# Attention: each row maximum negated as it is taken and one per slot, the row normalisation and the residual handed to GpSimd, the first shift folded into biases, x normalised on ScalarE

## The chip, the cores and the metric

One core of one Trainium2 chip runs the whole program. The metric is the device time of one execution in microseconds, as the median of three runs. The profile is one further execution.

## The reference, cut to what matters

A transformer layer (layer norm with an adaptive scale and shift, attention with 16 heads of width 32, feed forward) is followed by a second layer with two feed-forward sites. Batch 4, 1024 tokens, width 512, all float32. The change touches the first half of the first layer only:

```python
tp = (silu(time_emb) @ Wt + bt)[:, None, :]
shift_msa, scale_msa, gate_msa, shift_mlp, scale_mlp, gate_mlp = split(tp, 6, axis=-1)
h = layernorm(x, g1, be1) * (1.0 + scale_msa) + shift_msa
qkv = (h @ Wqkv + bqkv).reshape(B, L, 3, H, HD)
attn = softmax(einsum('blhd,bmhd->bhlm', q, k) * HD ** -0.5, axis=-1)
out = einsum('bhlm,bmhd->blhd', attn, v).reshape(B, L, D)
x = x + gate_msa * (out @ Wproj + bproj)
```

## The kernel before

The program has three stages: a prologue (conditioning vectors from 12 units of weights, and the attention weights split into high and low halves), attention over 4 batches, and feed forward. Each engine runs its own instruction stream in order, and semaphores tie the streams together. Every float32 product is made of three half-width products of high and low parts.

Attention runs as a software pipeline. A batch is a `window`; three windows run in a hardware loop, and the fourth (`last`) is written out behind it. A window has 16 heads of 8 slots (`h`, `r`). In slot `r` of head `h` TensorE makes two blocks of transposed scores into `s_exp` (L583), ScalarE exponentiates them into `p32` (L743), and GpSimd makes the low part of the pair of blocks, `p_lo` (L810), for seven of the eight pairs; VectorE does the pair 7 (L899). TensorE multiplies the pair of three slots earlier with v (`use_pair`, L603 and L605, 16 matmuls). A ring of four buffers holds the pairs, so the exponentials of slot `r` need the pair `r - 4` to have been used.

The maxima for head `h + 1` are taken meanwhile: TensorE makes scores of 128 rows by 1024 columns into `s_max` (L562), VectorE reduces them (`take_max`, L889). Eight such steps make a head, placed by `SM_AT` with two in slot 0 and none in slot 7. After the eighth, VectorE negates and scales all eight at once (L893), TensorE turns them into a row (`row_of_maxima`, L572, slot 7), and ScalarE copies the row under q (`take_row`, L728, 1 partition by 1024). The exponentials of head `h + 1` need that row.

`empty_pv` (ScalarE, L724) copies each half of a finished head's sums into `raw`, and `normalise` (VectorE) takes the reciprocal of the row sums (L906), adds the high and low halves (L907) and multiplies (L913) into `o_rows`.

Dense work is filled in between by a table (`places`). Head 0 transposes the last batch's attention output (tasks "o"). Heads 1 to 3 hold eight output products (tasks "p", three, three and two), each followed by `residual` on VectorE (L881, L884), with `add_bias` on GpSimd (L796) ahead of it and x moved in and out by DMA. Head 4 transposes the next batch's x (tasks "x"); ScalarE writes each result twice, as float32 into `r32` (L686) and as the high part (L681). Heads 5 to 15 hold 24 tasks "qk" and "v", with 3, 3, 1, 1, 2, 3, 2, 1, 3, 3 and 2 in the heads 5 to 15. A task there spreads over two slots, with half of its product in each. The last window has no tasks from head 4 on. x itself is normalised in place by VectorE (L850) in heads 3 and 4, from the statistics of heads 1 and 2 and a power on GpSimd (L789).

## Time and profile before

| | |
|---|---|
| median of 3 runs | 3048.27 us (3046.27 to 3050.67) |
| profiled execution, its own time | 3050.44 us |
| its span, first to last instruction | 3048.6 us |
| mean granted TensorE clock | 0.932 of full speed |
| PE / DVE / ACT / POOL busy | 2722.6 / 2005.6 / 1080.1 / 1140.7 us |
| first exponential of attention | 208.0 us |
| last exponential of attention | 1594.2 us |

PE is TensorE, PEld its weight loads, DVE VectorE, ACT ScalarE, POOL GpSimd. The busy shares are averages over stages with different limits, so they are read by stage.

### The profile page before, as it was taken

How to read it: one execution, taken by the hardware profiler on the slowest of the kernel's cores; microseconds unless marked ns; L12 is line 12 of the kernel's file. 1: busy time of each engine (PE TensorE's matmuls, PEld its weight loads, DVE VectorE, ACT ScalarE, POOL GpSimd, SP SyncE). 2: the span in 40 equal slices, each digit the busy share in tenths (PEclk: the TensorE clock that was granted, in tenths of full speed). 3: DMA queues.
4: the chain of work that ended last, by engine and by line, in shares of the span. 5: the costliest groups of instructions: out<-in, count | busy, mean ns of one | idle time of the engine just before them, and what ended most of it. 6: DMA issues, size and time to landing. Idle time of an engine off the chain costs nothing. (4 is left out here: it accounts for less than half of the span.)

```text
span 3048.6 us, 52825 instructions
## 1 busy us (share of the span) xinstructions
PE 2722.6 (89%) x19896; PEld 1424.0 (47%) x19896; DVE 2005.6 (66%) x2726; ACT 1080.1 (35%) x1847; POOL 1140.7 (37%) x664
## 2 busy tenths in 40 slices
PE   8588889778988789887776999999999999999997
PEld 6344455444554445544343444444444444444443
DVE  2449888898888888888885746544555336534554
ACT  1234655555555655645452421211122111211111
POOL 0126656666667666766672111100211012100210
PEclk7788989999899989988887999999999999999999
DMA  6021000210012000120003410010001000110001
GB/s 251 2 78 62 17 22 19 88 46 22 17 60 70 24 22 17 52 77 22 22 1 136 148 56 7 35 35 1 8 8 61 3 1 8 35 35 1 8 8 62
DMA packets 48827, 125.47 MB, mean 41 GB/s; under 512 B 9224, under 2 KB 9352, under 8 KB 43164
## 3 DMA queue, kind: packets, MB, share of 16 engines
q1 hardware_dynamic: 48576, 122.02, 12.3%
q8 instruction: 170, 2.79, 0.4%
q14 instruction: 81, 0.66, 0.1%
HBM read 75.70 MB, written 21.05 MB: 32 GB/s over the span
## 5 line engine op out<-in xcount | busy, mean ns | idle before, releaser
L810 POOL TENSOR_TENSOR p_lo<-p 128x1024 f16<-128x1024 f32 x448 | 857.2, 1928 | 578.9 <-ACT p L743 578.3
L743 ACT ACTIVATE p<-s_exp 128x512 f32<-128x512 f32 x1024 | 558.0, 599 | 418.3 <-PE s_exp L583 412.0
L889 DVE TENSOR_REDUCE row_max<-s_max 128x1 f32<-128x1024 f32 x512 | 607.1, 1213 | 106.0 <-PE s_max L562 105.5
L1217 ACT ACTIVATE fr<-hid,cols 128x512 f32<-128x512 f32 x256 | 176.1, 688 | 967.2 <-PE hid L1167 965.4
L1300 DVE CAST a_hi<-fr 128x512 f16<-128x512 f32 x256 | 122.1, 477 | 567.1 <-ACT fr L1217 564.7
L1268 POOL TENSOR_TENSOR frstd<-fvar_eps,minus_half 128x4 f32<-128x4 f32 x25 | 25.6, 1023 | 1077.2 <-DVE fvar_eps L1330 1077.2
L562 PE MATMUL s_max<-k_st,q_st 96*128 96x512 f16 x1024 | 346.0, 423 | 66.7 <-DVE row_max L889 46.9
L1167 PE MATMUL hid<-fh_hi,wf_hi 128*128 128x512 f16 x1024 | 389.2, 380 | 6.6 <-DVE fh_lo L1302 6.6
L1167 PE MATMUL hid<-fh_lo,wf_hi 128*128 128x512 bf16 x1024 | 389.1, 380 | 0.0
L1167 PE MATMUL hid<-fh_hi,wf_lo 128*128 128x512 f16 x1024 | 389.1, 380 | 0.0
L1182 PE MATMUL acc<-wf_hi,a_hi 128*128 128x512 f16 x1024 | 388.1, 379 | 0.0
L1182 PE MATMUL acc<-wf_lo,a_hi 128*128 128x512 bf16 x1024 | 388.1, 379 | 0.0
L1182 PE MATMUL acc<-wf_hi,a_lo 128*128 128x512 f16 x1024 | 388.1, 379 | 0.0
L583 PE MATMUL s_exp<-q_st,k_st 97*128 97x512 f16 x1024 | 348.6, 408 | 15.9 <-ACT q_st L728 9.7
L603 PE MATMUL pv<-v_all,p 128*128 128x65 f16 x4096 | 310.0, 194 | 7.3 <-POOL p_lo L810 4.5
L603 PEld LDWEIGHTS pv<-v_all,p 128*128 128x128 bf16 x4096 | 277.0, 100 | 76.3 <-issue 20.2
L605 PE MATMUL pv<-v_all,p_lo 128*128 128x33 f16 x4096 | 300.0, 182 | 0.0
L605 PEld LDWEIGHTS pv<-v_all,p_lo 128*128 128x128 f16 x4096 | 260.9, 98 | 53.0 <-issue 14.2
L1302 DVE TENSOR_TENSOR a_lo<-fr,a_hi 128x512 bf16<-128x512 f32 x256 | 197.3, 771 | 8.8
L583 PEld LDWEIGHTS s_exp<-q_st,k_st 97*128 97x128 f16 x1024 | 101.7, 100 | 204.4 <-ACT p L743 81.3
L913 DVE TENSOR_TENSOR o_rows<-o_sum,inv_l 128x128 f32<-128x128 f32 x128 | 162.0, 1265 | 13.7 <-DVE o_sum L907 0.5
L1167 PEld LDWEIGHTS hid<-fh_hi,wf_hi 128*128 128x128 f16 x1024 | 100.4, 98 | 125.9 <-issue 8.8
(155 smaller groups left out, 3543.9 us busy)
## 6 DMA issues: line engine op xcount, KB each, us to landing
stage<-in_ada SPq DMA_DIRECT2D x12, 1024.0 KB, 8.5
xr<-in_x SPq DMA_DIRECT2D x40, 256.0 KB, 4.0
x_dram<-xr SPq DMA_DIRECT2D x40, 256.0 KB, 2.4
fx<-x_dram SPq DMA_DIRECT2D x10, 1024.0 KB, 4.8
fgates<-in_w SPq DMA_DIRECT2D x10, 1024.0 KB, 4.9
xt<-in_x SPq DMA_DIRECT2D x8, 1024.0 KB, 11.2
q_st<-qk_hi SPq DMA_DIRECT2D x128, 64.0 KB, 2.0
k_st<-qk_hi SPq DMA_DIRECT2D x128, 64.0 KB, 2.0
```

Of the source, the lines that this page charges most:

```text
L562: mm = nc.tensor.matmul(s_max[(SM_USES * h + i) % 2][:, j, :], q[0:STACK, i * P:(i + 1) * P], k[0:STACK, j * TILE:(j + 1) * TILE], start=T ...
L583: nc.tensor.matmul(s_exp[i % 2][:], k_st[h % NST][0:STACK + 1, kc * P:(kc + 1) * P], q_st[h % NST][0:STACK + 1, half * TILE:(half + 1) * T ...
L603: nc.tensor.matmul(pv[:, g, 0:VW], hi[:, 2 * at + 1:2 * (at + P):2], v_all[:, h, kc, 0:VW], start=(r % 4 == 0 and c == 0 and g == 0), stop ...
L605: mm = nc.tensor.matmul(pv[:, g, HD:VW], p_lo[r % RING][:, c, g * P:(g + 1) * P], v_all[:, h, kc, HD:VW], start=False, stop=(r % 4 == 3 an ...
L743: nc.scalar.activation(p32[r % RING][:, i % 2, :], s_exp[i % 2][:], ACT.Exp, scale=SCALE).then_inc(exp_done, 1)
L810: nc.gpsimd.tensor_tensor(p_lo[r % RING][:].rearrange("p c n -> p (c n)"), flat, flat.bitcast(BF16)[:, 1::2], ALU.subtract).then_inc(lo_po ...
L889: nc.vector.tensor_reduce(row_max[:, e, i:i + 1], s_max[(SM_USES * h + i) % 2][:], mybir.AxisListType.XY, ALU.max).then_inc(sm_free, 1)
L913: nc.vector.tensor_tensor(o_rows[:, TG * half:TG * (half + 1), h * HD:(h + 1) * HD], o_sum[half][:], inv_l[half][:].unsqueeze(2).to_broadc ...
L1167: mm = nc.tensor.matmul(hid[m % 2][:], w[:, un, kc, col:col + P], a[u][:, kc, :], start=(kc == 0 and k == 0), stop=(kc == KC - 1 and k == 2))
L1182: mm = nc.tensor.matmul(acc[g][:], a[m % 4][:, g * P:(g + 1) * P], w[:, un, kc, :], start=(m == 0 and k == 0), stop=(last and k == 2))
L1217: nc.scalar.activation(r32[n % 4][:], src, func, bias=bias, scale=scale).then_inc(r32_full, 1)
L1302: nc.vector.tensor_tensor(lo, r32[n % 4][:], hi, ALU.subtract).then_inc(split_done, 1)
```

## The change

- The reduction writes the negated maximum straight into `neg_max` (now bfloat16), and the factor 1/64 sits in the identity that makes the row. The instruction that negated and scaled all eight is gone, with its semaphore.
- The eight maxima of a head stand one in each slot, two slots further ahead (`SM_AHEAD`), so the row is made in slot 6 and copied in slot 7, ahead of that slot's exponentials.
- Of `normalise`, VectorE keeps the reciprocal; the addition and the multiplication go to GpSimd, ahead of the low part of slots 1 and 5. The addition of the residual goes to GpSimd as well, a slot after VectorE's gated product.
- x is normalised on ScalarE, as scale and bias of an activation; GpSimd makes one more small product for it.
- The shift is multiplied with the weights once in the prologue (96 more matmul instructions of the form 128x4, in the order of units changed so that the first three adaptive units come first) and goes into the biases of q, k and the output. So the transposed x is only scaled, and the float32 copy `r32` is gone.

The diff, cut to what the argument speaks of:

```diff
-SM_AT = ((0, 1), (2,), (3,), (4,), (5,), (6,), (7,), ())
-ROW_AT = 7
+SM_AHEAD = 2
+ROW_AT = 8 - SM_AHEAD
...
+            pe.wait_ge(shift_ready, 1)
+            for n, u in att_units[:U_PROJ]:
+                pe.wait_ge(stage_in[n], 16)
+                for m in range(KC):
+                    for kc in range(KC):
+                        mm = nc.tensor.matmul(fold[:, KC * u + m, :], stage[n][:, kc, m * P:(m + 1) * P],
+                                              t["ln_b"][:, 0, kc, 0:NB], start=(kc == 0), stop=(kc == KC - 1))
+                mm.then_inc(unit_used, 1)
...
+    def max_step(h, r, last):
+
+        n, i = divmod(8 * h + r + 8 + SM_AHEAD, 8)
+        return (n, i) if n < H or not last else None
...
-                        sm = SM_AT[r] if h + 1 < H or not last else ()
-                        for i in sm[0:1]:
-                            scores_for_max(b, h + 1, i)
+                        step = max_step(h, r, last)
+                        if step and r != ROW_AT:
+                            scores_for_max(b, *step)
                         scores_for_exp(b, h, 2 * r)
                         scores_for_exp(b, h, 2 * r + 1)
-                        for i in sm[1:]:
-                            scores_for_max(b, h + 1, i)
...
                         if r == ROW_AT and (h + 1 < H or not last):
                             row_of_maxima(b, h + 1)
+                        if step and r == ROW_AT:
+                            scores_for_max(b, *step)
...
-            def high_of_x(n, done, src, place, **func):
-
-                nc.scalar.activation(r32[n % R32][:], src, ACT.Identity, **func)
-                high(done, [(src, place)], **func)
...
+                for g in groups:
+                    nc.scalar.activation(xt[u][:, g, :], xt[u][:, g, :], ACT.Identity, scale=rstd[:, u, g:g + 1],
+                                         bias=shift[:, u, g:g + 1]).then_inc(x_ready, 1)
...
+                        if r == ROW_AT + 1 and (h + 1 < H or not last):
+                            take_row(b, h + 1)
...
+            def residual(b, n, done, value):
+                pool.wait_ge(done, value)
+                pool.wait_ge(x_biased, b * 8 + n + 1)
+                nc.gpsimd.tensor_tensor(xr[n % 4][:], gated[n % 2][:], xr[n % 4][:], ALU.add).then_inc(x1_ready, 1)
+
+            def normalise(b, h, half):
+
+                n = 2 * h + half
+                pool.wait_ge(raw_done, b * (2 * H) + n + 2)
+                nc.gpsimd.tensor_tensor(o_sum[half][:], raw[half][:, :, HD:2 * HD], raw[half][:, :, 0:HD],
+                                        ALU.add).then_inc(sum_done, 1)
...
+                pool.wait_ge(inv_done, b * (2 * H) + n + 1)
+                pool.wait_ge(sum_done, b * (2 * H) + n + 1)
+                nc.gpsimd.tensor_tensor(o_rows[:, TG * half:TG * (half + 1), h * HD:(h + 1) * HD], o_sum[half][:],
+                                        inv_l[half][:].unsqueeze(2).to_broadcast([P, TG, HD]),
+                                        ALU.mult).then_inc(o_ready, 1)
...
-                nc.vector.tensor_reduce(row_max[:, e, i:i + 1], s_max[(SM_USES * h + i) % 2][:], mybir.AxisListType.XY,
-                                        ALU.max).then_inc(sm_free, 1)
-                if i == GPB - 1:
-                    dve.wait_ge(sm_free, b * (GPB * H) + GPB * h + GPB + 1)
-                    nc.vector.tensor_scalar(neg_max[:, e, :], row_max[:, e, :], -1.0 / M_UNIT, None,
-                                            ALU.mult).then_inc(max_done, 1)
+                nc.vector.tensor_reduce(neg_max[:, e, i:i + 1], s_max[(SM_USES * h + i) % 2][:], AX_XY, ALU.max,
+                                        negate=True).then_inc(sm_free, 1)
```

On VectorE, in slots 0 and 1 of head 7 of the looped window, this stood there before (L899 is the low part of pair 7 of head 6; `inv_l`, `o_sum` and `o_rows` are the three steps of `normalise`):

```order
L858 SCALAR_TENSOR_TENSOR qk_lo<-bg,cols,qk_hi 128x512
L889 TENSOR_REDUCE row_max<-s_max 128x1
L888 REGISTER_ALU
L889 TENSOR_REDUCE row_max<-s_max 128x1
L897 REGISTER_ALU
L899 TENSOR_TENSOR p_lo<-p_3 128x1024
L888 REGISTER_ALU
L889 TENSOR_REDUCE row_max<-s_max 128x1
L905 REGISTER_ALU
L906 RECIPROCAL inv_l<-raw 128x4
L907 TENSOR_TENSOR o_sum<-raw 128x128
L913 TENSOR_TENSOR o_rows<-o_sum,inv_l 128x4x32
```

and this stands there now:

```order
L934 SCALAR_TENSOR_TENSOR qk_lo<-bg,qk_bias_att,qk_hi 128x512
L962 REGISTER_ALU
L963 TENSOR_REDUCE neg_max<-s_max 128x1
L967 REGISTER_ALU
L969 TENSOR_TENSOR p_lo<-p_3 128x1024
L975 REGISTER_ALU
L976 RECIPROCAL inv_l<-raw 128x4
L962 REGISTER_ALU
L963 TENSOR_REDUCE neg_max<-s_max 128x1
```

The addition and the multiplication are gone, one reduction stands where two stood, and the reciprocal follows the low part. On GpSimd, where there were only low parts and register steps, a head without output tasks now reads, in its slots 0 and 1 (L886 is the low part):

```order
L886 TENSOR_TENSOR p_lo<-p_0 128x1024
L855 REGISTER_ALU
L856 TENSOR_TENSOR o_sum<-raw 128x128
L862 TENSOR_TENSOR o_rows<-o_sum,inv_l 128x4x32
L884 REGISTER_ALU
L886 TENSOR_TENSOR p_lo<-p_1 128x1024
```

The same two operations stand once more ahead of the low part of slot 5, so a head puts four operations of 128 columns into GpSimd's stream. On TensorE, around the row of maxima at the end of head 7, this stood before (L572 is the row, L562 the scores for the maxima, L583 those for the exponentials):

```order
L605 MATMUL pv<-v_all,p_lo 128x33
L572 MATMUL s_max<-ident,neg_max 1x128 x8
L560 REGISTER_ALU
L562 MATMUL s_max<-k_st,q_st 128x512 x2
L580 REGISTER_ALU
L582 REGISTER_ALU
L583 MATMUL s_exp<-q_st,k_st 128x512
```

and now this stands there (L610 the row, L600 the maxima, L621 the exponentials):

```order
L606 REGISTER_ALU
L610 MATMUL s_max<-ident_row,neg_max 1x128 x8
L600 MATMUL s_max<-k_st,q_st 128x512 x2
L596 REGISTER_ALU
L600 MATMUL s_max<-k_st,q_st 128x512 x2
L620 REGISTER_ALU
L621 MATMUL s_exp<-q_st,k_st 128x512
```

Behind the row come two blocks of scores for the head after next, one from slot 6 and one from slot 7, and then the exponentials of slot 7, not those of the next head.

## Rows read from the trace of the kernel before

**Rows 1.** Windows: length, busy us (count) of PE, PEld, DVE, ACT, POOL, clock, DMA

```profile
0.00:88.40 88.40, 72.28 (x296) 47.70 (x296) 19.10 (x35) 9.09 (x6) 0.20 (x4) 0.72 0.57 217
...
562.10:917.00 354.90, 301.08 (x3233) 175.47 (x3232) 300.07 (x345) 194.73 (x359) 228.32 (x122) 0.93 0.14 40
...
1264.90:1596.20 331.30, 253.98 (x2742) 138.35 (x2739) 280.82 (x268) 165.78 (x310) 226.70 (x119) 0.85 0.11 33
```

**Rows 2.** Heads 0 to 5, 7, 11 and 15 of batch 1, as windows

```profile
562.10:580.30 18.20, 16.07 (x154) 10.23 (x153) 14.41 (x16) 14.59 (x26) 15.99 (x10) 0.94 0.08 22
580.30:605.40 25.10, 19.59 (x206) 10.52 (x205) 24.36 (x32) 10.15 (x20) 16.59 (x9) 1.00 0.22 72
605.40:629.10 23.70, 19.80 (x206) 10.56 (x205) 22.95 (x33) 10.13 (x19) 19.65 (x11) 1.00 0.30 89
629.10:654.50 25.40, 18.58 (x193) 9.73 (x192) 23.92 (x26) 10.04 (x19) 17.43 (x9) 0.90 0.15 49
654.50:681.50 27.00, 19.44 (x217) 13.02 (x216) 21.73 (x27) 20.93 (x36) 13.52 (x7) 0.90 0.05 12
681.50:701.70 20.20, 18.70 (x196) 10.12 (x193) 17.00 (x20) 12.20 (x24) 13.18 (x7) 1.00 0.08 20
...
721.80:741.70 19.90, 15.78 (x181) 8.60 (x180) 17.59 (x19) 10.71 (x20) 13.23 (x7) 0.92 0.10 26
...
806.90:827.10 20.20, 18.23 (x193) 9.74 (x192) 17.89 (x20) 11.42 (x21) 13.17 (x7) 0.92 0.11 27
...
889.80:917.00 27.20, 19.30 (x241) 10.97 (x240) 19.92 (x27) 13.37 (x25) 13.17 (x7) 0.92 0.45 150
```

**Rows 3.** Windows of the last batch: heads 4 to 14, head 15

```profile
1359.80:1584.00 224.20, 167.08 (x1847) 90.78 (x1846) 196.16 (x180) 111.50 (x209) 148.90 (x77) 0.83 0.08 22
1584.00:1596.20 12.20, 9.70 (x143) 6.08 (x141) 3.69 (x4) 9.32 (x18) 11.02 (x6) 0.78 0.01 1
```

**Rows 4.** Waits during attention: engine, releaser, us in total, times, longest

```profile
PE s_max L572 <- DVE neg_max L893: 105.5, 62, 3.9
```

**Rows 5.** Timeline of VectorE in a head 7: start, us, line, operation

```profile
1085.18 3.48 DVE L889 TENSOR_REDUCE row_max<-s_max 128x1 f32<-128x1024 f32 x3
...
1088.66 1.94 DVE L907 TENSOR_TENSOR o_sum<-raw 128x128 f32<-128x128 f32 x1
1090.70 1.80 DVE L913 TENSOR_TENSOR o_rows<-o_sum,inv_l 128x128 f32<-128x128 f32 x1
```

**Rows 6.** Timeline of ScalarE in a head 5: three slots, the row copy

```profile
1047.49 1.09 ACT L743 ACTIVATE p<-s_exp 128x512 f32<-128x512 f32 x2 [1.74 <-PE s_exp L583]
...
1050.09 1.09 ACT L743 ACTIVATE p<-s_exp 128x512 f32<-128x512 f32 x2
1051.40 1.09 ACT L743 ACTIVATE p<-s_exp 128x512 f32<-128x512 f32 x2 [0.22 <-PE s_exp L583]
...
1055.73 1.00 ACT L728 CAST q_st<-s_max 1x1024 f16<-1x1024 f32 x1 [1.03 <-PE s_max L572]
```

**Rows 7.** VectorE lines L913 and L893 during attention, ns min/median/max

```profile
L913 DVE TENSOR_TENSOR o_rows<-o_sum,inv_l x126: 291/1796/2009, 233.3 to 1589.2; 128x128 f32<-128x128 f32 x126
...
L893 DVE TENSOR_SCALAR neg_max<-row_max x63: 171/1081/1697, 222.8 to 1581.1; 128x8 f16<-128x8 f32 x63
```

**Rows 8.** Timeline of GpSimd in a head 7

```profile
1084.77 9.47 POOL L810 TENSOR_TENSOR p_lo<-p 128x1024 f16<-128x1024 f32 x5 [0.71 <-ACT p L743]
```

**Rows 9.** Timeline of GpSimd in head 2 of batch 1

```profile
608.45 2.25 POOL L796 TENSOR_TENSOR xr<-xr,gate_att 128x512 f32<-128x512 f32 x1
```

**Rows 10.** GpSimd line L796 during attention, ns min/median/max

```profile
L796 POOL TENSOR_TENSOR xr<-xr,gate_att x32: 1262/1314/2333, 213.7 to 1342.5; 128x512 f32<-128x512 f32 x32
```

**Rows 11.** Groups by line of GpSimd, mean ns

```profile
L1271 POOL COPY mask_b<-mask 128x8 f32 (+1 forms) x4 | 0.8, 191 | 0.0
```

**Rows 12.** Groups by line of TensorE in the prologue: busy, mean ns

```profile
L178 PE MATMUL p_vec<-sil,stage 128*128 128x4 f32 x256 | 44.0, 310 | 0.0
```

**Rows 13.** Groups by line of ScalarE

```profile
L686 ACT ACTIVATE r<-bg,ln_ab_att 128x512 f32<-128x512 f32 x24 | 18.7, 778 | 18.1 <-PE bg L495 18.0
```

More of the change, by code:

```diff
@@ L71 @@
 RING = 4
-R32 = 2
+LO_SEED = 2
+X1_SEED = 2
 LAG = 3
@@ L162, in _, with adaptive @@
         def _(pe):
-            pe.wait_ge(bv_rep, 1)
-            pe.wait_ge(stage_in[0], 16)
-            for kc in range(KC):
-                mm = nc.tensor.matmul(p_bv[0:NB, :], bv4[:, kc, :], stage[0][:, kc, :], start=(kc == 0), stop=(kc == KC - 1))
-            mm.then_inc(unit_used, 1)
-            pe.wait_ge(sil_done, 1)
-            for n, unit in ada_units:
+            def adaptive(n, unit):
                 site, part = divmod(unit, 3)
@@ L187, in _ @@
                 mm.then_inc(unit_used, 1)
+            pe.wait_ge(sil_done, 1)
+            for n in range(3):
+                adaptive(n, n)
+            pe.wait_ge(shift_ready, 1)
[6 more added lines that the diff above has]
+                mm.then_inc(unit_used, 1)
+            n = att_units[U_PROJ][0]
+            pe.wait_ge(bv_ready, 1)
+            pe.wait_ge(stage_in[n], 16)
+            for kc in range(KC):
+                mm = nc.tensor.matmul(p_bv[0:NB, :], bv4[:, kc, :], stage[n][:, kc, :], start=(kc == 0), stop=(kc == KC - 1))
+            mm.then_inc(unit_used, 1)
+            for n in range(first_late, len(turns)):
+                adaptive(n, n - N_ATT_UNITS)
         @block.vector
@@ L658, in _ @@
             row_of_maxima(0, 0)
+            for i in range(SM_AHEAD):
+                scores_for_max(0, 1, i)
             pe.wait_ge(k_rows, NST)
@@ L703, in empty_bg @@
             def empty_bg(b, task):
-                kind, n, s = task[0], bg_at[task], sp_at[task]
+                kind, n = task[0], bg_at[task]
                 act.wait_ge(bg_full, b * NBG + n + 1)
@@ L749, in window @@
                                     empty_pv(b, h, 0)
-                                if r == ROW_AT and (h + 1 < H or not last):
-                                    take_row(b, h + 1)
+                        if (3, 4) <= (h, r) < (4, 4) and not last:
+                            normalise_x(b + 1, h - 3, [r % TG])
                 empty_pv(b, H - 1, 1)
@@ L756, in _ @@
             norm_vectors(0)
+            for u in range(NT):
+                normalise_x(0, u, range(TG))
             act.wait_ge(ab_ready, 2)
@@ L802, in window @@
                 for h in range(H):
-                    for r in POOL_PAIRS:
+                    for r in range(8):
+                        task = filled(h, r, 2)
+                        if task and task[0] == "p":
+                            residual(b, task[1], gated_done, b * 8 + task[1] + 1)
                         if (h, r) in bias_at:
@@ L811, in window @@
                                                 flat.bitcast(BF16)[:, 1::2], ALU.subtract).then_inc(lo_pool, 1)
+                for half in range(2):
+                    normalise(b, H - 1, half)
             nc.gpsimd.memset(v_all[:, :, :, VW - 1], 1.0).then_inc(consts, 1)
@@ L942, in window @@
+                        if not last and h in (1, 2) and r in (2, 3, 6, 7):
+                            statistics(b + 1, h - 1, [(2, 3, 6, 7).index(r)])
                 low_part(b, H - 1, 7)
                 for half in range(2):
-                    normalise(b, H - 1, half)
+                    inverse_sum(b, H - 1, half)
             for i in range(2):
                 nc.vector.memset(inv_l[0][:, i:i + 1], 0.0).then_inc(exp_done, 1)
-            nc.vector.memset(t["minus_half"][:], -0.5).then_inc(bg_lo, R32)
@@ L973, in _ @@
                 take_max(0, 0, i)
+            for i in range(SM_AHEAD):
+                take_max(0, 1, i)
             with dve.Fori(0, NB - 1) as b:
```

190 lines of the change are left out of this document (100 added, 90 removed).

## The prediction

> **What bounds the kernel now.** I read the windows by stage first. Attention takes 354.1, 354.9, 347.9 and 331.3 us for its four batches; [rows 1] has the second and the last. There VectorE is the busiest engine beside TensorE (300.07 and 280.82 us), and GpSimd has much room (228.32). The change hardly touches anything behind attention.
>
> Next, the heads of batch 1 as windows [rows 2]. The reader is to see that a head takes about 20 us whether it holds three dense tasks (head 5, 20.2), two (head 11, 20.2) or one (head 7, 19.9), though TensorE has a third less to do in head 7. What stays is VectorE at 17 to 18 us. In heads 1 to 3 it is busy 24.36 of 25.1, 22.95 of 23.7 and 23.92 of 25.4 us: the bound. In the last batch, without tasks, eleven heads take 224.2 us, 20.4 each, of which VectorE is busy 17.8 [rows 3].
>
> The waits add the other part: TensorE waits for `neg_max` 62 times, 105.5 us together, 1.7 per head [rows 4]. The scaling that it waits for lasts 0.17 us at best and 1.08 at the median, and the multiplication L913 0.29 at best and 1.80 at the median [rows 7]. These are instructions with small operands that are held up, and the timelines show by what: GpSimd runs five low parts back to back in 9.47 us from 1084.77 [rows 8], and L907 and L913 take 1.94 and 1.80 us beside them [rows 5]. By the Trainium skill (GPSIMD Engine Reference, section 1, Specifications) GpSimd and VectorE share their SBUF interface when VectorE has two SBUF inputs; these rows agree.
>
> **VectorE, part by part.** Per head it loses two additions, two multiplications (1.8 to 1.9 us each when held, 0.3 when free) and the scaling, 2 to 7 us together. In heads 1 to 3 it loses the residual's additions too. What is left in head 7 is eight maxima of 1.16 (3.48 for three, [rows 5]) and some 3 us of low part, reciprocals and dense halves: about 12.5 us, and 17 in heads 1 to 3, where the statistics stay. So VectorE stops being the bound everywhere. What is late next is TensorE in dense heads and GpSimd in the others.
>
> **TensorE's floor.** The exponentials' starts give the slots while nothing else interferes: 1047.49 to 1050.09 is a slot with half a dense task, 2.60 us, and 1050.09 to 1051.40 one without, 1.31 [rows 6]. Their difference, 1.29, is six matmuls of 512 columns. The row's eight small products have a third of these columns, so 0.5 us (estimate). A head with three tasks needs 6 x 2.60 + 2 x 1.31 + 0.5 = 18.7 us, and one with two tasks 4 x 2.60 + 4 x 1.31 + 0.5 = 16.1. The row copy of 1.00 us [rows 6] now stands ahead of slot 7's exponentials, and TensorE's second maximum waits for it. In a head with three tasks slot 6 has dense work to cover it; with fewer it costs about 1.0. So 18.7 and 17.1 us.
>
> **GpSimd's floor.** A low part takes 1.89 (9.47 for five, [rows 8]), so seven take 13.2. The four new operations have 128 columns; no row shows one. The nearest rows are 1.26 us at least for the same kind at 512 columns [rows 10] and 0.19 for a copy of 8 columns [rows 11]. Between these a straight line gives 0.45, four make 1.8, with 0.8 and 5.0 as the ends. I take 1.8, since an elementwise loop should go by columns. Against contention: VectorE keeps one low part per head with SBUF inputs, and an addition of GpSimd that started beside one took 2.25 instead of 1.26 [rows 9, 10], so 1.0 per head. Waits on its own results: 0.2 (estimate, the 0.10 us between the end of L907 at 1090.60 and the start of L913 at 1090.70, [rows 5], twice). The sum is 16.2 us. No engine that bounds here is busy all the time: in the last batch VectorE idles 2.55 us per head, 1.7 of it the wait for `neg_max`, and 0.85 remains [rows 3, 4]. I put that on heads that GpSimd bounds: 17.05.
>
> By the Trainium skill (GPSIMD Engine Reference, section 4.1, Engine selection) elementwise work with two inputs belongs on VectorE, since GpSimd takes about twice as long. That speaks against this change. Taken from the free VectorE rows of 0.29 us it would give about 0.6 per operation, 0.6 us more per head than the line, and still less than VectorE pays when held.
>
> **Heads 0 to 4.** Head 0 stays at 18.2: GpSimd has 15.99 busy there and gets nothing but three additions that it had. Each residual or bias costs GpSimd 1.26 [rows 10]. Head 1: 17.05 + 3 x 1.26 = 20.9 (two residuals, one bias). Head 2: 17.05 + 6 x 1.26 + 1.2 for the power and its product = 25.9, against 23.7 now, so it gets slower. Head 3: 17.05 + 4 x 1.26 + 1.2 = 23.3. Head 4: 27.0 is a chain of transposition, two passes of ScalarE and one of VectorE for each of eight tasks; eight passes of 0.78 [rows 13], 0.68 where they overlap, go, which makes 21.5. The normalisation put on ScalarE instead, eight passes of about 0.78 in heads 3 and 4, is hidden: ScalarE is busy 10.04 of 25.4 in head 3 and would be busy 20.93 - 6.2 + 3.1 = 17.8 of 21.5 in head 4 [rows 2]; uncovered it would cost 6.2 us per batch. The five make 109.8 us against 119.4.
>
> **The sum.** Heads 5 to 15 of a looped batch: five with three tasks, 93.5; three with two, 51.3; three with one at 17.05, 51.2; and 7.0 at the loop's end, where head 15 takes 27.2 and its like, head 11, 20.2 [rows 2]. That is 203.0 us against 235.5. Batch: 312.8 against 354.9, 42.1 saved, and the same in the other two. Last batch: 18.2 + 20.9 + 24.7 + 22.1 for heads 0 to 3 (no power there), 11 x 17.05 = 187.6, and 12.2 as before [rows 3]: 285.7 against 331.3, 45.6 saved. Attention saves 3 x 42.1 + 45.6 = 172 us.
>
> The prologue loses. TensorE is busy 72.28 of its 88.40 us [rows 1], without a gap of length once the first unit is in. The fold adds 96 instructions of the kind that takes 44.0 us for 256 [rows 12], 0.172 each: 16.5 us, and 1.5 for two waits on VectorE's small steps. Against that the first transposed x saves 8 passes of ScalarE and starts later by a chain over GpSimd and ScalarE: 7 us saved (estimate: 8 x 0.78 for the passes, the rest by GpSimd's memsets no longer holding up VectorE). Net 11 lost. The end of attention (GpSimd 2.5 us per bias and residual, against 2.6 us per output product) changes by less than 1.
>
> So 3050.4 - 172 + 11 = 2889 for the profiled execution, whose time is 2.2 above the median: **2887 us**. Changes within 0.2% (6 us) of 3048.3 can't be told from none.
>
> **Rivals.**
> - *Exponentials late.* The row copy and the shift of the maxima put TensorE and ScalarE in turn on the path, and the clock, 0.83 of full speed in the last batch's heads [rows 3], does not rise. 1.0 us more in each of 64 heads: 2951. For it: bounds change from head to head, and a ring of four pairs evens out little. Against: slot 7's wait is one per head, where 1.7 goes.
> - *No loss at all on GpSimd.* Contention and the 0.85 both vanish (1.85 us in the 6 heads per looped batch and 14 of the last that GpSimd bounds, 32 in all): 2828. For it: five low parts back to back at 1.89 [rows 8].
> - *Dear small operations.* A 128-column operation costs like 512 columns, 1.26: 3.2 us more per head, so that GpSimd sets nearly every head at 20.2. The looped batches come to 348.6 and the last to 329.9, and with the prologue's 11: 3039.
> - *Slower (the other side).* The same place, a higher price: if each of the four takes as long as a whole low part, 1.89, a head takes 22.8, attention loses 129 us and the total is 3188. It decides from 1.3 us per operation on; below, the change gains.
> - *The change does nothing.* TensorE's work in all heads is somehow the bound. Head 7 at 19.9 us with 12.9 us of slots speaks against it. 3048 and the prologue's loss within it.
>
> **Chances.** Forecast (2850 to 2925) 0.57; exponentials late 0.20; no loss on GpSimd 0.12; dear operations 0.05; slower 0.04; nothing 0.02. The range reaches half-way into the second and third: 2830 to 2955. Faster by over 0.2%: 0.94, within 0.02, slower 0.04.
>
> **What the profile after would show.** Right: heads with one task and the last batch's at about 17 us and GpSimd busy 15 to 16 of them; heads with three tasks at 18.7 to 19; no wait of TensorE for maxima; o_sum and o_rows on GpSimd near 0.45; head 2 slower than 23.7; the prologue's end 18 us later. Wrong: o_sum on GpSimd at 1 us or more; GpSimd idle in light heads while these still take over 18.5 (then the exponentials are late); the reductions longer than 1.2 with their half-width output.

## The result and the profile after

The changed kernel takes 2905.64 us (median of 4, 2901.46 to 2910.61), the one before 3048.26 (3046.27 to 3050.67): ratio 0.9532, 95% interval 0.9514 to 0.955. The prediction was 2887.0 us.

First the windows that answer to [rows 1]: the prologue up to the end of its last product for the output's bias, then batch 1 and the last batch, cut at the starts of the first exponentials. Columns: window and length, busy us (instructions) of PE, PEld, DVE, ACT and POOL, granted clock, DMA share, GB/s.

```profile
0.00:106.70 106.70, 90.81 (x392) 67.06 (x392) 19.27 (x37) 9.09 (x6) 0.20 (x4) 0.76 0.49 180
541.30:862.80 321.50, 291.63 (x3232) 173.13 (x3232) 221.97 (x248) 195.60 (x362) 270.29 (x196) 0.96 0.16 45
1175.50:1448.00 272.50, 225.20 (x2737) 124.25 (x2735) 178.63 (x181) 168.08 (x310) 263.15 (x188) 0.94 0.14 39
```

Batch 1 goes from 354.9 to 321.5 us and the last batch from 331.3 to 272.5. VectorE falls from 300 to 222 us busy in batch 1, GpSimd rises from 228 to 270. In the last batch GpSimd is now busy 263.15 of 272.5 us: it bounds.

The same nine heads of batch 1 as in [rows 2] (0 to 5, 7, 11, 15), same columns:

```profile
541.30:560.30 19.00, 15.62 (x148) 9.92 (x148) 12.94 (x15) 14.40 (x27) 16.67 (x10) 0.85 0.02 5
560.30:580.20 19.90, 19.57 (x207) 10.74 (x206) 16.98 (x24) 10.13 (x19) 18.42 (x14) 1.00 0.23 72
580.20:602.10 21.90, 19.91 (x207) 10.59 (x206) 17.16 (x26) 10.24 (x19) 21.26 (x18) 1.00 0.32 98
602.10:627.10 25.00, 20.47 (x193) 10.53 (x192) 13.50 (x15) 13.36 (x25) 24.64 (x20) 0.83 0.14 43
627.10:648.90 21.80, 18.04 (x201) 12.56 (x200) 16.01 (x19) 18.06 (x32) 16.15 (x12) 0.89 0.14 38
648.90:668.90 20.00, 19.78 (x209) 10.91 (x208) 12.40 (x15) 12.22 (x23) 15.74 (x11) 0.99 0.09 22
688.90:704.60 15.70, 14.78 (x182) 8.33 (x181) 13.37 (x14) 10.82 (x21) 14.21 (x11) 1.00 0.08 19
757.70:775.70 18.00, 17.10 (x193) 9.38 (x192) 14.16 (x15) 11.47 (x21) 15.65 (x11) 1.00 0.06 16
830.90:862.80 31.90, 21.54 (x247) 12.07 (x245) 16.65 (x18) 13.34 (x25) 17.32 (x15) 0.86 0.44 140
```

The heads 5, 11 and 7, with three, two and one dense tasks, took 20.2, 20.2 and 19.9 us before; now they take 20.0, 18.0 and 15.7 (rows 6, 8 and 7 of the fence). TensorE is busy 19.78 of 20.0 in the first kind. In heads 1 to 3 GpSimd is busy 18.42, 21.26 and 24.64: the bound there. Head 15, with two tasks like head 11, takes 13.9 us more than it (7.0 before).

The last batch answers to [rows 3]: heads 4 to 14, then head 15.

```profile
1256.60:1431.80 175.20, 140.64 (x1842) 76.74 (x1841) 121.33 (x119) 113.62 (x209) 170.29 (x123) 0.95 0.12 32
1431.80:1448.00 16.20, 10.78 (x144) 6.23 (x143) 3.93 (x5) 9.44 (x18) 15.91 (x11) 0.69 0.01 2
```

Eleven heads take 15.93 us each instead of 20.4, and GpSimd is busy for 97% of them.

The waits during attention (waiting engine, tile and line, releaser, us in total, times, longest), for [rows 4]:

```profile
PEld pv L641 <- POOL p_lo L886: 81.1, 78, 3.1
PE pv L641 <- POOL p_lo L886: 51.0, 60, 2.9
...
PE s_max L600 <- ACT q_st L771: 32.1, 39, 1.8
...
PE s_max L600 <- DVE neg_max L963: 2.7, 9, 0.4
...
PE s_max L610 <- DVE neg_max L963: 1.3, 1, 1.3
```

Before, TensorE waited for VectorE's maxima not only at the row (105.5 us, [rows 4]), but also at the scores for the maxima, until VectorE had read the buffer that they go into:

```profile
PE s_max L562 <- DVE row_max L889: 46.1, 36, 2.7
```

The two together, 151.6 us, have shrunk to 4.0. What TensorE waits for now is above all GpSimd's low parts (51.0 us), and ScalarE's copy of the row (32.1 us), a wait at L600 that is new. The moved instructions, minimum/median/maximum ns during attention:

```profile
L856 POOL TENSOR_TENSOR o_sum<-raw x128: 450/456/1440, 245.8 to 1453.8; 128x128 f32<-128x128 f32 x128
L862 POOL TENSOR_TENSOR o_rows<-o_sum,inv_l x128: 398/399/1386, 246.4 to 1454.4; 128x128 f32<-128x128 f32 x128
L886 POOL TENSOR_TENSOR p_lo<-p x448: 1883/1892/2966, 221.4 to 1449.9; 128x1024 f16<-128x1024 f32 x150
L963 DVE TENSOR_REDUCE neg_max<-s_max x511: 1189/1217/1229, 207.1 to 1425.9; 128x1 bf16<-128x1024 f32 x171
```

An addition takes 0.456 us on GpSimd and a multiplication 0.399, and the median low part stays at 1.89.

### The profile page after: what moved, and what is told of

Its sections match the earlier page's. It is cut to its first block and busy times, and to the rows that moved or that the text cites. A ratio compares the mean times of both kernels' runs of the same rounds, so it can differ in the third digit from the quotient of the medians.

```text
span 2901.7 us, 53094 instructions
## 1 busy us (share of the span) xinstructions
PE 2679.8 (92%) x19992; PEld 1419.3 (49%) x19992; DVE 1651.9 (57%) x2337; ACT 1084.8 (37%) x1855; POOL 1312.8 (45%) x968
## 3 DMA queue, kind: packets, MB, share of 16 engines
q1 hardware_dynamic: 48576, 122.02, 13.1%
## 5 line engine op out<-in xcount | busy, mean ns | idle before, releaser
L886 POOL TENSOR_TENSOR p_lo<-p 128x1024 f16<-128x1024 f32 x448 | 875.2, 1973 | 228.3 <-ACT p L789 227.8
L963 DVE TENSOR_REDUCE neg_max<-s_max 128x1 bf16<-128x1024 f32 x512 | 615.3, 1218 | 208.3 <-PE s_max L600 205.7
L600 PE MATMUL s_max<-k_st,q_st 96*128 96x512 f16 x1024 | 323.3, 399 | 54.4 <-ACT q_st L771 32.1
L621 PE MATMUL s_exp<-q_st,k_st 97*128 97x512 f16 x1024 | 335.8, 396 | 14.5 <-ACT p L789 6.2
L641 PEld LDWEIGHTS pv<-v_all,p 128*128 128x128 bf16 x4096 | 269.0, 99 | 133.4 <-POOL p_lo L886 81.1
L621 PEld LDWEIGHTS s_exp<-q_st,k_st 97*128 97x128 f16 x1024 | 101.6, 100 | 177.9 <-ACT p L789 81.4
L1223 PEld LDWEIGHTS hid<-fh_hi,wf_lo 128*128 128x128 bf16 x1024 | 100.4, 98 | 121.5 <-issue 1.1
```

The source lines that it names most:

```text
L600: mm = nc.tensor.matmul(s_max[(SM_USES * h + i) % 2][:, j, :], q[0:STACK, i * P:(i + 1) * P], k[0:STACK, j * TILE:(j + 1) * TILE], start=T ...
L621: nc.tensor.matmul(s_exp[i % 2][:], k_st[h % NST][0:STACK + 1, kc * P:(kc + 1) * P], q_st[h % NST][0:STACK + 1, half * TILE:(half + 1) * T ...
L641: nc.tensor.matmul(pv[:, g, 0:VW], hi[:, 2 * at + 1:2 * (at + P):2], v_all[:, h, kc, 0:VW], start=(r % 4 == 0 and c == 0 and g == 0), stop ...
L886: nc.gpsimd.tensor_tensor(p_lo[r % RING][:].rearrange("p c n -> p (c n)"), flat, flat.bitcast(BF16)[:, 1::2], ALU.subtract).then_inc(lo_po ...
L963: nc.vector.tensor_reduce(neg_max[:, e, i:i + 1], s_max[(SM_USES * h + i) % 2][:], AX_XY, ALU.max, negate=True).then_inc(sm_free, 1)
L1223: mm = nc.tensor.matmul(hid[m % 2][:], w[:, un, kc, col:col + P], a[u][:, kc, :], start=(kc == 0 and k == 0), stop=(kc == KC - 1 and k == 2))
```

## The experiments

A head's time below is always from the start of its first exponential to that of the next head's. "Undone" means that the changed kernel has this part as it was before. Each ratio is to the kernel before, on the same chip.

**The normalisation alone undone.** VectorE adds and multiplies again; the rest of the change stays.

```diff
-                nc.gpsimd.tensor_tensor(o_sum[half][:], raw[half][:, :, HD:2 * HD], ...
+                nc.vector.tensor_tensor(o_sum[half][:], raw[half][:, :, HD:2 * HD], ...
```

> The changed kernel with one part undone: the addition and the multiplication of the row normalisation are back on VectorE, in slots 1 and 4, everything else as changed. Theory A (VectorE's load was the bound of light heads, and the move of the normalisation carries much of the gain): VectorE has 9.4 us of maxima, 1.8 of low part, 0.3 of reciprocals and four operations of 0.3 to 1.9, so 13 to 17 us and more with dense halves; heads 1 to 3 and those with one or two tasks get 1 to 2.5 us longer, those with three stay at 20: 2935 to 2955 us. Theory B (the gain comes from the new places of the maxima and the row, which take TensorE's wait away): within 10 us of the changed kernel's 2905.6.

Measured: 2986.36 us, ratio 0.9787 (0.977 to 0.9805): 81 us more than the change, more than either theory gave. The addition and the multiplication on VectorE in this kernel, and its waits for the maxima:

```profile
L971 DVE TENSOR_TENSOR o_sum<-raw x128: 256/438/1983, 246.1 to 1538.5; 128x128 f32<-128x128 f32 x128
L977 DVE TENSOR_TENSOR o_rows<-o_sum,inv_l x128: 291/1796/1910, 248.2 to 1538.9; 128x128 f32<-128x128 f32 x128
...
PE s_max L610 <- DVE neg_max L957: 46.6, 53, 3.0
...
PE s_max L600 <- DVE neg_max L957: 30.6, 25, 2.3
```

The median multiplication is back at 1.80 us, though 0.29 is possible, and with it 77.2 us of waits for maxima, half of the 151.6 before, early as the maxima now are. So with the held instructions ahead of the maxima the new places leave half of the wait standing. That they are not needed to remove it, the next run shows.

**The places of the maxima alone undone.**

```diff
-SM_AHEAD = 2
-ROW_AT = 8 - SM_AHEAD
+SM_AT = ((0, 1), (2,), (3,), (4,), (5,), (6,), (7,), ())
+ROW_AT = 7
```

> The changed kernel with the maxima and the row back in their old slots (two in slot 0, none in slot 7, the row in slot 7 and its copy behind the exponentials); negation in the reduction, normalisation and residual stay as changed. Theory A: without the held scaling and with VectorE no longer late, the row costs TensorE under 1 us a head: 2915 to 2960 us. Theory B: most of the 105 us of waiting comes back: 2985 to 3010 us.

Measured: 2882.46 us, ratio 0.9454 (0.9438 to 0.9469). Both theories missed the sign: the old places are faster, by 23 us. Three-task heads take 19.2 us instead of 20.0; in batch 1 these five heads give 3.5 of the 5.5 us that the batch wins. TensorE has no wait for the row copy at its scores for the maxima, but one at the scores for the exponentials, 18.6 us in all where the change has 32.1. Its waits for maxima stay small in the old places too (6.7 us).

**The residual alone undone.**

```diff
-                        if task and task[0] == "p":
-                            residual(b, task[1], gated_done, b * 8 + task[1] + 1)
...
+                nc.vector.tensor_tensor(xr[n % 4][:], gated[n % 2][:], xr[n % 4][:], ALU.add).then_inc(x1_ready, 1)
```

> The changed kernel with only the residual's addition back on VectorE. Theory A: GpSimd bounds heads 1 to 3 (busy 19.7, 21.6 and 23.5 to 25.4 us), and gets 10 us less per batch; VectorE (14 to 19 us there) takes 8 additions of 0.7 to 1.7. Heads 1 to 3 fall by up to 6 us per batch, to TensorE's 20 each: 2885 to 2905 us. Theory B (VectorE bounds these heads whenever it has the additions): 2915 to 2930 us.

Measured: 2891.07 us, ratio 0.9485 (0.9469 to 0.9501), 14.5 less than the change, as theory A had it. Head 3 of batch 1 falls from 25.0 to 20.6 us.

**The normalisation alone done**, in the kernel before.

```diff
-                nc.vector.tensor_tensor(o_sum[half][:], raw[half][:, :, HD:2 * HD], raw[half][:, :, 0:HD],
+                nc.gpsimd.tensor_tensor(o_sum[half][:], raw[half][:, :, HD:2 * HD], raw[half][:, :, 0:HD],
...
-                nc.vector.tensor_tensor(o_rows[:, TG * half:TG * (half + 1), h * HD:(h + 1) * HD], o_sum[half][:],
+                nc.gpsimd.tensor_tensor(o_rows[:, TG * half:TG * (half + 1), h * HD:(h + 1) * HD], o_sum[half][:],
```

> The kernel before with one part of the change alone: addition and multiplication of the normalisation on GpSimd, reciprocal on VectorE. Theory A: light heads go from 20.2 to about 17.5 us (the row's wait stays), heads 1 to 3 lose 2 to 3 us each, heads with three tasks stay at 20: 2940 to 2975 us. Theory B: the wait for the row and not VectorE's load sets the head: 3010 to 3030 us.

Measured: 2870.21 us, ratio 0.9411 (0.9395 to 0.9426). This was the surprise, 70 us below theory A's band: one part brings 178 us, and the whole change 143. The others together cost 35. Its heads 3, 4 and 5 of batch 1, and heads 5 to 14 of the last batch:

```profile
583.80:609.00 25.20, 18.56 (x191) 9.66 (x192) 23.90 (x22) 10.14 (x19) 21.95 (x15) 0.88 0.20 64
609.00:635.50 26.50, 19.14 (x216) 12.77 (x215) 20.35 (x23) 20.92 (x36) 16.10 (x11) 0.92 0.05 12
635.50:654.80 19.30, 18.49 (x193) 10.13 (x193) 12.92 (x16) 12.23 (x24) 15.76 (x11) 1.00 0.07 18
1243.80:1402.00 158.20, 125.59 (x1679) 68.84 (x1677) 123.53 (x122) 102.31 (x190) 155.05 (x110) 0.98 0.09 21
```

The last batch's heads take 15.8 us each, as in the change, with GpSimd busy 98%. VectorE still bounds head 3 (23.90 of 25.2).

**The next x loaded later** in the changed kernel, behind the window's first stacks.

```diff
+                    if h == 0 and not last:
+                        for u in range(NT):
+                            sp.dma_start(xt[u][:], dram["x"][bass.ds(b * NT + (2 * NT + u), 1)]
+                                         .rearrange("t p g n -> p (t g) n")).then_inc(x_in[u], 16)
```

> The changed kernel with one edit: the next window's x (2 MB) is issued in head 0 of that window, behind the stacks of head 3, instead of ahead of the window's end. Nothing else moves. Question: the loop's edge costs 13 to 14 us in the changed kernel and in the three kernels made from it so far, and 7 in the kernel before and in the one that only moved the normalisation. Theory A (transfers): ScalarE's 9.31 us of waiting for nothing that the profile shows, ahead of its table load at the edge, is long because 2 MB of x are in flight there; then the edge falls to about 7 to 9 us, and the time by 2 x 5 = 10 to 12 us, to 2893 to 2897. Theory B (the stream of instructions itself, or what the engines have queued at the edge, sets it): the edge stays at 13 to 14 and the time at 2904 to 2908. By either, heads 0 to 2 may lose a little if x comes late for the first task of the window.

Measured: 2901.63 us, ratio 0.9509 (0.949 to 0.9527), not told apart from the change. Head 15 falls by 2.4 and 1.6 us in its two batches, and ScalarE's wait ahead of its table load at the first edge from 9.3 to 6.9 us (at the second from 10.0 to 8.4). So the transfers are a small part. (Measured against a head of equally many tasks, the edge of the kernel with the normalisation alone done is 9.5, not 7 as the expectation has it.)

**The row copy behind slot 7's exponentials**, with slot 7's maximum behind them on TensorE.

```diff
-                        if step and r != ROW_AT:
+                        if step and r < ROW_AT:
...
-                        if step and r == ROW_AT:
+                        if step and r >= ROW_AT:
```

> The changed kernel with the copy of the row of maxima back behind slot 7's exponentials on ScalarE, and the maxima of slot 7 behind that slot's scores on TensorE; the other maxima stay one per slot and two slots ahead. Old places for all of them gave 2882.5 us, 23 below the change. Theory A (the copy ahead of the exponentials is what costs: 1.0 us on ScalarE in front of slot 7's exponentials, 64 times, 0.8 us of it seen in heads of three tasks): heads of three tasks fall from 20.0 to 19.2, and the time to 2880 to 2888. Theory B (what costs is the scores for the maxima two slots ahead, which sit ahead of each slot's scores on TensorE): no change, 2902 to 2908.

Measured: 2978.32 us, ratio 0.9765 (0.9749 to 0.9782): 73 slower than the change, against both theories. Its wait for the row copy:

```profile
PE s_max L600 <- ACT q_st L771: 99.2, 62, 1.9
```

It is 67 us longer than the change's 32.1. With maxima that run past the row, a later copy stops TensorE.

**The next maximum behind the dense piece of slot 6.**

```diff
-                        if step and r == ROW_AT:
-                            scores_for_max(b, *step)
                         if (h, r) in dense and not (last and h >= 4):
                             dense_piece(b, h, r)
+                        if step and r == ROW_AT:
+                            scores_for_max(b, *step)
```

> The changed kernel with one swap on TensorE: in slot 6, in which the row of maxima is built, the scores for the next maximum stand behind the slot's piece of dense work instead of ahead of it. ScalarE's row copy stays where it is. In the changed kernel TensorE waits at these scores 38 times for that copy, 0.83 us each (31.6 us), in the kernel with the old slots never. Theory A (that wait is what the new places cost): in heads with dense work in slot 6 it goes, three-task heads fall from 20.0 to 19.2 us, 2880 to 2888. Theory B (the row copy in front of slot 7's exponentials on ScalarE costs, not this wait): unchanged, 2902 to 2908. Theory C (the maximum then comes so late that the row of the next head waits for it on VectorE): slower than 2915.

Measured: 2896.48 us, ratio 0.9502 (0.9486 to 0.9518). That is 9 us less than the change, between the theories. The three-task heads stay at 20.1, and the wait hardly moves:

```profile
PE s_max L600 <- ACT q_st L771: 27.5, 39, 1.4
```

In the change these waits lie elsewhere: 1.2 to 1.8 us in heads 0, 3 and 4 of batch 1, none in its head 5 of three tasks, 0.6 in the lighter heads, which GpSimd or the dense work sets anyway. So they explain a part of the 23 us at most, and the 0.8 us of a three-task head is none of it.

Where that 0.8 arises can be read from head 5 of batch 1, cut at the start of slot 6. First the change (slots 0 to 5, slots 6 and 7), then the kernel with the old places:

```profile
648.91:662.27 13.36, 13.14 (x143) 7.14 (x141) 9.17 (x12) 8.05 (x15) 11.79 (x9) 0.98 0.09 22
662.27:668.86 6.59, 6.59 (x65) 3.72 (x66) 3.18 (x4) 4.13 (x7) 3.95 (x3) 1.00 0.08 20
```

```profile
644.38:658.14 13.76, 13.65 (x145) 7.40 (x146) 11.27 (x13) 8.06 (x16) 10.87 (x9) 1.00 0.07 17
658.14:663.68 5.54, 5.49 (x59) 3.19 (x60) 1.71 (x3) 4.13 (x8) 3.81 (x3) 1.00 0.14 36
```

The new places take two steps of scores for the maxima (four matmuls of 512 columns, 0.86 us by the 1.29 for six) out of slots 0 to 5 and put them into slots 6 and 7. There TensorE is busy all the time, and they cost 1.05 us. Slots 0 to 5 give back only 0.40: slot 5, which has no dense work, falls from 1.31 to 1.16 us, and ScalarE is busy with its two exponentials for 1.08 of that. This is a reading of the traces that no run tests.

**More work for GpSimd**: two more additions per half in the changed kernel.

```diff
+                for k in range(2):
+                    nc.gpsimd.tensor_tensor(again[2 * half + k][:], raw[half][:, :, HD:2 * HD], raw[half][:, :, 0:HD],
+                                            ALU.add).then_inc(sum_done, 1)
```

> The changed kernel with two more additions of 128 x 128 elements per half on GpSimd (four per head, 256 in all, the same form as the addition of the normalisation, into buffers of their own; their results are not used, and the output stays that of the reference). One takes 0.45 us, so a head gains 1.8 us on GpSimd. Theory A (GpSimd sets the heads of the last batch and those of one task, TensorE and ScalarE those of two and three tasks): last batch's light heads go from 15.9 to 17.7 us (11 of them, +20), one-task heads of the other batches from 15.5 to 17.3 (3 heads x 3, +16), heads 1 to 4 gain 1.8 in each batch (+25 to 29), heads of three tasks nearly nothing (0 to 0.5, up to +10): 2965 to 2985 us. Theory B (GpSimd has room in all of them, the heads are set by waits between TensorE and ScalarE): under +20, 2906 to 2925. Theory C (every small instruction on GpSimd holds VectorE or TensorE up elsewhere too): all 64 heads gain 1.8 or more, 3020 and above.

Measured: 2957.55 us, ratio 0.9695 (0.9679 to 0.9711), 52 more than the change; theory A gave 60 to 80. Heads 4 to 14 of the last batch as one window, and the added operation:

```profile
1289.00:1482.80 193.80, 151.99 (x1843) 82.43 (x1842) 122.71 (x120) 113.58 (x210) 189.71 (x166) 0.88 0.11 29
...
L860 POOL TENSOR_TENSOR again<-raw x256: 447/455/1441, 250.0 to 1508.0; 128x128 f32<-128x128 f32 x128
```

Eleven heads take 17.62 us each instead of 15.93, and 4 x 0.455 is 1.82: these heads pay 1.69 us, nearly the whole dose, with GpSimd busy 98%. Three-task heads of batch 1 stay at 19.7 to 20.7 us: GpSimd had 4.3 us of room there. The estimate was high in the one-task heads, where head 7 of batch 1 stayed at 15.9 and head 8 went from 15.3 to 17.4; that the ring of four pairs lets one head's excess run into the next is a guess.

**Pair 3's low part on VectorE too**, on top of the normalisation alone done.

```diff
-DVE_PAIRS = (7,)
+DVE_PAIRS = (3, 7)
```

> The kernel before with the addition and the multiplication of the normalisation on GpSimd (which alone gave 2870.2 us), and the low part of pair 3 of each head on VectorE as well as that of pair 7, at slot 4. That takes 1.9 us per head from GpSimd and puts 1.7 to 1.8 on VectorE. Theory A (GpSimd sets the light heads, 15.6 us, and VectorE has 12.5 to 13.5 of them busy): last batch's light heads fall to 14.3 to 15, heads 3 and 4 fall by 1 to 2, heads of three tasks do not move: 2835 to 2852 us. Theory B (the heads are set by the chain of scores, exponential and value products, so that GpSimd's time is no bound): 2868 to 2873. Theory C (VectorE was the bound at 36 instructions per head and becomes it again; its maxima come late): 2885 and above.

Measured: 2903.73 us, ratio 0.9521 (0.9505 to 0.9536): 34 slower than without it, theory C. Heads 1 and 8 of batch 1, heads 4 to 14 of the last batch, and a wait:

```profile
551.00:574.10 23.10, 20.80 (x202) 10.82 (x204) 21.79 (x30) 10.13 (x19) 16.90 (x11) 0.93 0.25 79
704.10:721.80 17.70, 16.32 (x181) 8.86 (x181) 13.68 (x15) 10.72 (x20) 13.62 (x10) 0.90 0.09 21
...
1264.60:1434.30 169.70, 142.65 (x1848) 80.12 (x1847) 146.67 (x144) 112.52 (x210) 159.43 (x110) 0.94 0.11 30
...
PE s_max L572 <- DVE neg_max L913: 37.9, 36, 4.9
```

The last batch's light heads win 0.4 us each (15.4), not 0.6 to 1.3, and in batch 1 heads 0, 1, 7 and 8 lose 2 to 3 (without the edit head 1 takes 20.2 and head 8 15.7). In batches 0 and 2 heads 7 and 8 lose only 0.2 to 0.5. In head 1 VectorE is busy 21.79 of 23.1 us again, where the low part stands ahead of the maxima. TensorE waits 37.9 us for maxima, where the kernel without this edit has 20.8.

**Places and residual undone together**: both edits above.

```diff
-SM_AHEAD = 2
+SM_AT = ((0, 1), (2,), (3,), (4,), (5,), (6,), (7,), ())
...
-                            residual(b, task[1], gated_done, b * 8 + task[1] + 1)
```

> The changed kernel with two parts undone together: maxima and the row copy in their old slots, and the residual's second addition back on VectorE. What is left of the change is the normalisation on GpSimd, the fold and x normalised on ScalarE. Each of the two undone alone took 23 and 14.5 us off. Theory A (two separate costs, each with its own place: a wait of TensorE in the dense heads, GpSimd's queue in heads 1 to 4): they add up, 2905.6 - 37.6 = 2868, 2862 to 2876, the same as the kernel before with the normalisation alone on GpSimd (2870.2), so that the fold and x on ScalarE are worth nothing together. Theory B (both cost through the same queue of GpSimd, so that either cures both): 2878 to 2884.

Measured: 2861.79 us, ratio 0.9387 (0.9372 to 0.9403): 43.8 off, where the two alone gave 23.2 and 14.5. They add up, with 6 us more, at the lower end of theory A's band. Heads 1 to 5 of batch 1, then head 15:

```profile
549.40:569.10 19.70, 19.22 (x206) 10.50 (x205) 19.36 (x27) 10.14 (x19) 17.89 (x13) 1.00 0.29 93
569.10:589.40 20.30, 19.38 (x206) 10.42 (x205) 19.90 (x28) 10.13 (x19) 18.74 (x15) 1.00 0.31 90
589.40:610.60 21.20, 18.54 (x193) 9.47 (x192) 16.43 (x17) 13.23 (x24) 20.84 (x16) 0.92 0.21 68
610.60:631.20 20.60, 17.92 (x202) 12.14 (x201) 15.43 (x18) 18.08 (x33) 16.78 (x12) 0.91 0.06 16
631.20:650.50 19.30, 19.30 (x206) 10.59 (x205) 12.98 (x14) 12.23 (x23) 14.68 (x11) 1.00 0.09 22
810.00:841.60 31.60, 22.25 (x249) 12.36 (x247) 17.88 (x19) 13.29 (x26) 18.31 (x15) 0.89 0.42 138
```

**x back on VectorE** in the changed kernel.

```diff
-                    nc.scalar.activation(xt[u][:, g, :], xt[u][:, g, :], ACT.Identity, scale=rstd[:, u, g:g + 1],
-                                         bias=shift[:, u, g:g + 1]).then_inc(x_ready, 1)
+                    nc.vector.tensor_scalar(xt[u][:, g, :], xt[u][:, g, :], mv[:, u, g, 0:1], rstd[:, u, g:g + 1],
+                                            ALU.subtract, ALU.mult).then_inc(x_ready, 1)
```

> The changed kernel with x normalised by VectorE again (one instruction per group with the mean and the inverse deviation, 8 per window in head 3 and at the start), instead of by ScalarE with scale and shift. Everything else is that of the change. Theory A (ScalarE was behind in head 3, VectorE has room now that the normalisation is gone): heads 3 and 4 fall by 1 to 3 us together in each window, the loop's edge falls from 13.4 towards 7 if ScalarE's own longer stream of instructions made it, and the prologue is within 3 us: 2890 to 2902. Theory B (it was free on ScalarE and is free on VectorE): 2902 to 2908. Theory C (VectorE's chain in head 3 was the bound before, rows of 23.7 and 25.4 us there): 2912 to 2925.

Measured: 2913.92 us, ratio 0.9559 (0.9543 to 0.9575): 8.3 slower, theory C's sign with a smaller size. The interval just overlaps the change's (0.9514 to 0.955), so the sum is barely told apart; the single windows differ by more. The first exponential comes at 227.2 instead of 220.3, head 4 of batch 1 takes 27.4 instead of 21.8 (head 3 22.8 instead of 25.0), and the edge falls from 13.9 to 9.1 us. x on ScalarE gains about 7 in the prologue and 3.4 per window, and pays 4 to 5 at each edge.

**Normalisation and x moved, nothing else**: the kernel before with these two parts, no fold.

```diff
-                    nc.vector.tensor_scalar(xt[u][:, g, :], xt[u][:, g, :], mv[:, u, g, 0:1], rstd[:, u, g:g + 1],
-                                            ALU.subtract, ALU.mult).then_inc(x_ready, 1)
+                    nc.scalar.activation(xt[u][:, g, :], xt[u][:, g, :], ACT.Identity, scale=rstd[:, u, g:g + 1],
+                                         bias=shift[:, u, g:g + 1]).then_inc(x_ready, 1)
```

> The kernel before with two parts of the change alone: the addition and the multiplication of the normalisation on GpSimd, and x normalised on ScalarE in the change's places. No fold: the bias of the first shift is added as in the kernel before, with its second evacuation of the x tasks into r32. With the fold, and the rest the same, it was 2861.8; with x on VectorE and no fold 2870.2. Starting from 2870.2: x on ScalarE takes the first exponential from 209 to about 202 (-7, by what x back on VectorE added to the prologue) and gives 4.5 us more at each of the two loop edges (+9). Heads 3 and 4 decide: 25.2 + 26.5 us without, 21.2 + 20.6 with x on ScalarE and the fold. Theory A (all of those 10 us per window are VectorE's relief of x): 2870.2 - 7 + 9 - 30 = 2842, 2838 to 2848. Theory B (head 4's part is the fold's single evacuation, since ScalarE is busy for 23.7 us of head 4 without it and 20.4 with it): head 3 at 21.2 and head 4 at 24.5 to 25, 2852 to 2860. Theory C (the fold's prologue price of 12 us is made by something else and stays): 2862 and above.

Measured: 2849.52 us (2848.63 to 2856.52), ratio 0.9351 (0.9338 to 0.9364). This is the fastest kernel of the study, 56 us below the change. It lies between the bands of theories A and B. Heads 3 and 4 of batch 1:

```profile
571.80:592.50 20.70, 17.62 (x195) 9.16 (x194) 18.12 (x18) 13.25 (x24) 20.34 (x16) 1.00 0.21 69
592.50:619.40 26.90, 18.26 (x216) 12.45 (x215) 17.18 (x18) 23.63 (x41) 17.76 (x12) 0.94 0.07 18
```

Head 3 has the whole gain (25.2 to 20.7), head 4 none (26.5 to 26.9). Its 20.6 us come only with the fold and x on ScalarE together: with the fold and x on VectorE it took 27.4. So theory A is wrong on head 4, and theory B, which gave the fold's single evacuation all of the gain and expected 24.5 to 25 here, is half right. The edge did not grow (head 15 at 27.3, 9.3 over head 11). The fold is now priced by the pair with and without it, 2861.8 against 2849.5. It costs 20.8 us in the prologue (first exponential at 221.2 against 200.4) and 4.3 to 4.6 at each edge, and brings 6 in each of three heads 4: 12 us lost. The pair differs in one thing more: the kernel with the fold also has the negation in the reduction. No run has that part alone, so the 12 us are those of both. TensorE's waits for maxima are 12.4 us with it and 16.0 without.

ScalarE's table load at the first edge shows the edge's part, in the kernel before, the change, and this last kernel (idle time ahead of it last in the row):

```profile
L692 ACT ACT_TABLE_LOAD x1 | 1.3, 1283 | 5.6 <-issue 5.6
```

```profile
L726 ACT ACT_TABLE_LOAD x1 | 1.3, 1283 | 9.3 <-issue 9.3
```

```profile
L696 ACT ACT_TABLE_LOAD x1 | 1.3, 1283 | 6.1 <-issue 6.1
```

In the kernel with x back on VectorE it is 5.6, with places and residual undone 10.7. Over all runs it is 5.2 to 6.1 us at the two edges without the pair of fold and x on ScalarE, and 6.9 to 11.4 with both; either alone leaves it short. What ScalarE does in it no row says; that stays open.

## Why the prediction came close, and where it missed

**VectorE as the bound, held by GpSimd:** right, and shown from both sides. Moving the two operations alone gave 178 us; putting them back brought 1.80 us multiplications and 77 us of waits for maxima. That GpSimd holds them the trace of the kernel before shows: of the 128 multiplications L913, the 40 beside which GpSimd ran nothing took 0.291 to 0.294 us each, and every one of over 0.8 us ended 0.14 to 0.15 us after an instruction of GpSimd had ended. This one came just ahead of the five low parts of [rows 8]:

```profile
1084.31 0.29 DVE L913 TENSOR_TENSOR o_rows<-o_sum,inv_l 128x128 f32<-128x128 f32 x1
```

By the Trainium skill (GPSIMD Engine Reference, section 4.1, Engine selection) an elementwise operation with two inputs takes GpSimd about twice as long. For the single free instruction the runs agree, with 0.456 us on GpSimd against 0.256 at best on VectorE; for its choice of VectorE they decide the other way here, since beside GpSimd's low parts VectorE's multiplication took 1.80.

**The four small operations on GpSimd:** 0.45 each by the straight line, 0.456 and 0.399 measured.

**GpSimd's floor:** 16.2 us were worked out; the last batch's heads have 15.5 busy. The added 0.85 (VectorE's idle time put on a bound by GpSimd) was wrong: the heads take 15.93 and one-task heads 15.3 to 15.7, for 17.05. GpSimd, where it bounded, was busy 97% of the time, and of the dose of 1.82 us 1.69 showed. The last batch so saved 58.8 us, not 45.6 (13.2 more), although its head 15 took 16.2 instead of 12.2.

**Heads of three and two tasks:** 18.7 and 17.1 were too low: 20.0 and 18.1 measured, 9.1 us per looped batch (6.2 and 2.9). The sum took the 2.60 us of one slot for all that hold dense work. In head 6 of batch 1 the slots 0 and 3 take 3.03 and 2.86, and the slots 6 and 7 with the row 6.58 instead of 5.7. Of the 1.3 us in a three-task head 0.8 goes with the new places of the maxima (19.2 with the old). It is no wait that was found: the two suspects were each tried, and the windows above put it down to the scores moved into slots 6 and 7.

**Heads 0 to 4:** 109.8 predicted, 107.6 measured. Head 2 is faster than said (21.9, not 25.9), head 3 slower (25.0, not 23.3): GpSimd carried work over from one to the next, and was busy 24.64 us in head 3. That GpSimd bounds here was right. That the residual had to be there was not asked: it costs 14.5 us.

**The loop's edge:** 7.0 us were carried over from before; it became 13.1 and 13.9, 6.1 and 6.9 too little at the two edges. Of that 2.1 and 2.5 came with the normalisation alone (9.2 and 9.5), where head 11 got shorter and head 15 did not. The rest came with x and the fold, whose move was costed by busy time only.

**The prologue:** +11 predicted, +12.3 measured (first exponential 208.0 to 220.3). The fold's products are L195, 19.8 us where 16.5 were worked out; L202, for the output's bias, was there before:

```profile
L195 PE MATMUL p_fold<-ln_b,stage 128*128 128x4 f32 x96 | 19.8, 345 | 1.3 <-DVE one_plus L254 1.3
L202 PE MATMUL p_bv<-stage,bv 128*4 128x512 f32 x8 | 5.9, 911 | 0.4 <-DVE bv L260 0.4
```

ScalarE's copy of the norm's factors starts at 111.37 us instead of 90.93, 20.4 later where 18 were said.

**The sum:** attention saved 160.4 us, not 172: the three looped batches missed 9.0, 8.7 and 6.9 us, the last one gave 13.2 back. So the number came within 0.7% partly by luck, because errors of opposite sign met.

**What the sum could not see:** it credited the change as a whole. Its parts, each by a run: normalisation −178 alone; x on ScalarE −21 on top; the fold, with the negation in the reduction, +12; the new places +23 and the residual +14.5, together +44. The rival "exponentials late" had a true core: the row copy and shifted maxima do cost, 23 us and not 64, of which the waits at L600 are a part. The wait for maxima at the row, 1.7 us per head, needed no shift of maxima to go: with the normalisation alone moved it fell from 105.5 to 20.8 us.

## What to carry to other kernels

When small instructions last several times their best on one engine while another streams, look first at moving them to the streaming engine: two moves of 0.4 us each took 1.8 us instructions off the path. Then test the parts of a bundle one by one, from both ends; here the first part alone beat the bundle. An engine given work as it becomes the next bound pays for nearly all of it (1.69 of 1.82 us here), so stop before the residual, and price the loop's edge apart.
